# Where a decoder layer's mask and bias rows are loaded, and in which order the engines take up their work

## The chip, the cores and the metric

The kernel runs on all 8 cores of one Trainium2 chip. The batch is split: each core computes 2 of the 16 sequences, alone, with no traffic between cores. The metric is the device time of the slowest core, in microseconds. A core's engines are TensorE (PE in the rows), VectorE (DVE), ScalarE (ACT), GpSimd (POOL) and SyncE (SP), whose queue here only issues transfers.

## What is computed

Each sequence has 128 positions and width 256; there are 16 heads of 16. Three parts follow one another, each with a residual and a layer norm. Cut to what matters:

```python
def layer(x, ctx, mask):                     # x, ctx: (16, 128, 256); mask: (16, 128) of bool
    # 1: causal self-attention; bq, bk, bv, bo are added, bo and bv as rows over all positions
    Xn = layernorm(x) * ln_g + ln_b
    A = softmax(where(causal, (Xn @ Wq + bq) @ (Xn @ Wk + bk).T / 4, -inf))
    x = layernorm(x + A @ (Xn @ Wv + bv) @ Wo + bo)
    # 2: cross-attention to ctx; only keys whose mask is True count
    h = rmsnorm(x) * norm_w
    A = softmax(where(mask, (h @ wq.T) @ (ctx @ wk.T).T / 4, -inf)); A = nan_to_num(A)
    x = layernorm(x + sigmoid(h @ wg.T) * ((A @ (ctx @ wv.T)) @ wo.T))
    # 3: 8 experts of inner width 64, the best two of each position weighted by combine, and a shared one
    h = gelu(x @ wd + bd) * combine
    ffn = h @ wu + combine @ bu + gelu(x @ ws_d.T + bs_d) @ ws_u.T + bs_u
    return layernorm(x + ffn)
```

## The kernel before

One core works on its two sequences b = 0 and 1 in turns: while one of them waits for VectorE or ScalarE, TensorE works on the other. There is no scheduler; each engine runs the list that is written for it, in that order, and engines wait for each other by semaphores. So the order of the lines at the end of each engine's block is the order of the work.

Loads are issued by SyncE, one behind the other, each with a semaphore of its own: x of batch 0, query weights, x of batch 1, key and value weights, the context, the cross-attention's key and value weights, the mask twice (`mask_u`: both sequences' 256 bytes broadcast to 128 partitions; `maskc_u`: two bytes for each partition, the mask turned to columns), the output weights, then `row_bc`: three bias rows (bo, bs_u, bv) broadcast to 128 partitions, 384 KB in the destination. Behind these come the weights of the later stages. ScalarE issues one load, `vecs`, with the biases that are needed as columns.

TensorE first runs twelve warm-up products that read only constants (`keep_clock`, L686), then puts the causal mask of batch 0 into the score banks S (`causal_a`, L738), turns the normalized x, and projects. A softmax takes two passes: products of high halves give each head's maxima (`maxima`, L476 on VectorE), these are turned and subtracted (L751, L773), and then the full scores go through the exponential on ScalarE (`weights`, L344) in two halves. `attend` (L782, L788) multiplies the exponentials with ones, for the sums, and with the values.

The first attention product of batch 0 (`attend_a(0)`) waits for: the exponentials; GpSimd's `drop_later_keys` (L253), which zeroes future keys in the first half; the value bias, which GpSimd adds in `value_bias` (L247) from `row_bc`; and the masked copy of the cross values by ScalarE (`values_b`, L330), since these lie in the bank that the sums will take. GpSimd also adds bo to x (`residual_a`, L228) and bs_u to the second norm's output (`residual_c`, L233), and multiplies the cross-attention's ones by the mask (`counted_keys`, L239).

`masks` on VectorE (L575 to L586) makes of the mask bytes: columns `valid`, `counted` (all keys where none is valid) and `key_bias` for the exponential, and rows `mask_bf`, which TensorE multiplies by a tile `drop` of large negative numbers to keep masked keys out of the maxima (`masked_b`, L854).

In the expert stage TensorE alternates the two sequences: router logits, four expert products (`down`, L895), the shared one (`shared_down`, L903), the routing weights spread over partitions (`spread`, L916) and turned (`turn_comb`, L927), the residual and the up products into one bank (`residual_c`, `up_shared`, `up`; L943, L935, L950). VectorE ends with statistics and norm of batch 0, then of batch 1; each norm needs one power from GpSimd (`rstd`, L221). SyncE stores each output.

## Time and profile before

| what | value |
|---|---|
| median of 3 runs | 72.64 us (71.41 to 74.38) |
| the profiled execution's own time | 72.19 us |
| its spans, first to last instruction, by core | 68.2 to 69.9 us; the page is that of core 3, the slowest |
| TensorE, products | 56.6 us busy, 81% of the span, 646 instructions |
| VectorE | 43.0 us, 61%, 110 instructions |
| ScalarE | 21.8 us, 31% |
| GpSimd | 14.8 us, 21% |
| chain that ended last, by engine | PE 37%, DVE 19%, DMA 17%, SPq 7%, POOL 6% |
| by line | DMA row_bc<-in_rows 17%, SPq L190 7%, nm L476 6%, GA L782 6% |
| VectorE's idle time before `masks` | 2.6 us, for maskc_u |
| GpSimd's idle time before the value bias | 10.7 us, for row_bc |

The chain is followed back from the last instruction: at each step to what released it. Its shares say what the end of this one core hung on, in this one execution. A share of busy time is an average over stages that have different limits, and the time of the kernel is that of the slowest core, which need not be held up by what holds the next one.

### The profile page before, as it was taken

Reading aid. Unit: us, or ns where it says so; the run is one execution under the profiler, and the core shown is the slowest. Engines: PE = TensorE matmul, PEld = TensorE weight load, DVE = VectorE, ACT = ScalarE, POOL = GpSimd, SP = SyncE. Lnnn points to the kernel's source line nnn. Section 1 sums busy time; section 2 is a strip of 40 time slices with the busy share of each in tenths; the row PEclk is TensorE's granted clock in tenths of the full one; section 3 lists DMA queues with packets and bytes.
Section 4 is the critical chain, followed back from the end, with each engine's and each line's share of the span. In section 5 each row is a group of like instructions: output and inputs, shape, how many; then the busy total and the mean of one; then the engine's idle time right before and its main releaser. Section 6 shows DMA issues by size and latency. Waiting matters only on the chain.

```text
span 69.9 us, 1612 instructions; the slowest of 8 cores (68.2 to 69.9 us)
## 1 busy us (share of the span) xinstructions
PE 56.6 (81%) x646; PEld 42.2 (60%) x646; DVE 43.0 (61%) x110; ACT 21.8 (31%) x46; POOL 14.8 (21%) x38
## 2 busy tenths in 40 slices
PE   3996999999279998696985994963999999999600
PEld 1342989786058756574853764642798779988300
DVE  4635449706609985379968499955488773534530
ACT  2802242357310223800037400059703620190000
POOL 5932000000794007600034000034000060003030
PEclk9999999999999999999999999999999999999996
DMA  0958950049994000000000000000000000000102
GB/s 0 244 85 214 328 186 14 1 158 407 410 395 167 23 0 5 0 0 0 0 0 9 0 0 0 0 9 0 0 0 0 0 0 0 0 9 0 68 7 75
DMA packets 2822, 4.92 MB, mean 70 GB/s; under 512 B 768, under 2 KB 1408, under 8 KB 2816
## 3 DMA queue, kind: packets, MB, share of 16 engines
q1 hardware_dynamic: 2672, 4.83, 21.7%
q8 instruction: 5, 0.08, 0.5%
q10 hardware_dynamic: 144, 0.01, 0.2%
q14 instruction: 1, 0.01, 0.0%
HBM read 4.57 MB, written 0.26 MB: 69 GB/s over the span
## 4 chain that ended last, share of the span: by engine, by line
PE 37%; DVE 19%; DMA 17%; SPq 7%; POOL 6%; issue 5%; ACT 4%; POOLq 1%; DVEq 1%
DMA row_bc<-in_rows 17%; SPq L190 7%; DVE nm L476 6%; PE GA L782 6%; PE GA L895 5%; DVE rec L482 5%; PE GB L663 3%; ACT e L344 3%; PE GA L950 3%; PE GB L788 2%; PE GA L669 2%; POOL rs_r L221 2%; PE GA L663 2%; PE S L764 2%; DVE x L434 2%
## 5 line engine op out<-in xcount | busy, mean ns | idle before, releaser
L476 DVE TENSOR_REDUCE nm<-S 128x16 bf16<-128x2048 f32 x4 | 9.1, 2286 | 1.0 <-PE S L723 0.9
L482 DVE RECIPROCAL rec<-GA 128x256 f32<-128x256 f32 x4 | 7.0, 1757 | 3.8 <-PE GA L782 3.8
L339 ACT ACTIVATE nmt<-GB 128x128 bf16<-128x128 bf16 x4 | 1.1, 280 | 15.0 <-PE GB L751 15.0
L686 PE MATMUL S<-warm_bf 128*128 128x512 bf16 x12 | 4.1, 516 | 1.1 <-DVE warm_bf L593 1.1
L344 ACT ACTIVATE e<-S,key_bias 128x1024 f32<-128x1024 f32 x4 | 4.2, 1111 | 1.5 <-PE S L773 1.5
L221 POOL TENSOR_TENSOR rs_b<-mv_b,neg_half 128x1 f32<-128x1 f32 x2 | 1.1, 548 | 16.6 <-DVE mv_b L431 16.6
L344 ACT ACTIVATE e<-S 128x1024 f32<-128x1024 f32 x4 | 3.9, 1022 | 1.8 <-PE S L773 1.8
L895 PE MATMUL GA<-t,wdn 128*128 128x128 f32 x32 | 4.1, 277 | 0.0
L895 PEld LDWEIGHTS GA<-t,wdn 128*128 128x128 f32 x32 | 4.0, 192 | 0.1
L247 POOL TENSOR_TENSOR v_a<-v_a,row_bc 128x256 f32<-128x256 f32 x2 | 1.4, 724 | 10.7 <-DMA row_bc<-in_rows 10.7
L782 PE MATMUL GA<-e,den_a 128*32 128x256 f32 x32 | 2.1, 385 | 1.8 <-POOL e L253 1.8
L221 POOL TENSOR_TENSOR rs_r<-mv_r,neg_half 128x1 f32<-128x1 f32 x2 | 1.1, 547 | 11.2 <-DVE mv_r L492 11.2
L686 PEld LDWEIGHTS S<-warm_bf 128*128 128x128 bf16 x12 | 1.4, 126 | 3.3 <-issue 1.9
L471 DVE TENSOR_SCALAR q_b<-GB,parity 128x256 f32<-128x256 f32 x4 | 1.8, 479 | 2.6 <-PE GB L663 2.6
L663 PE MATMUL GB<-t,wb 128*128 128x128 f32 x16 | 2.3, 286 | 1.2 <-DVE t L464 1.2
L377 ACT ACTIVATE h<-GA,vecs 128x128 f32<-128x128 f32 x8 | 2.3, 368 | 2.8 <-PE GA L895 2.8
L669 PE MATMUL GB<-wb,o_t 128*128 128x256 f32 x8 | 2.2, 401 | 1.1 <-DVE o_t L485 1.1
L663 PEld LDWEIGHTS GB<-t,wb 128*128 128x128 f32 x16 | 1.9, 191 | 1.7 <-issue 0.9
L221 POOL TENSOR_TENSOR rs_c<-mv_c,neg_half 128x1 f32<-128x1 f32 x2 | 1.1, 548 | 8.5 <-DVE mv_c L431 8.5
L663 PE MATMUL GB<-t,wa 128*128 128x128 f32 x16 | 2.2, 281 | 0.6 <-ACT t L310 0.6
L782 PE MATMUL GA<-e,den_b 128*32 128x256 f32 x32 | 2.1, 385 | 0.6 <-ACT e L344 0.6
L782 PEld LDWEIGHTS GA<-e,den_a 128*32 128x32 f32 x32 | 0.8, 109 | 2.8 <-POOL e L253 2.3
(164 smaller groups left out, 131.0 us busy)
## 6 DMA issues: line engine op xcount, KB each, us to landing
wb<-in_wb SPq DMA_DIRECT2D x2, 512.0 KB, 10.7
wa<-in_wa SPq DMA_DIRECT2D x3, 256.0 KB, 5.5
wdn<-in_wdn SPq DMA_DIRECT2D x1, 584.0 KB, 10.1
wup<-in_wup SPq DMA_DIRECT2D x1, 512.0 KB, 9.1
row_bc<-in_rows SPq DMA_DIRECT2D x1, 384.0 KB, 11.8
x_in<-in_x SPq DMA_DIRECT2D x2, 128.0 KB, 3.1
c_t<-in_ctx SPq DMA_DIRECT2D x1, 256.0 KB, 5.9
wo_a<-in_wo_a SPq DMA_DIRECT2D x1, 256.0 KB, 11.5
```

Source lines behind the costliest of these rows:

```text
L190: sp.dma_start(dst, src).then_inc(loaded, 16)
L221: gp.tensor_tensor(rs[b][:, :], mv[b][:, 1:2], neg_half[:, 0:1], ALU.pow).then_inc(rs_ok[b], 1)
L344: ac.activation(e[b][:, 2 * j:2 * j + 2, :, :, :].rearrange("p r c a q -> p (r c a q)"), S[:, 2 * j:2 * j + 2, :, :, :].rearrange("p r c a ...
L377: last = ac.activation(h[b][:, j, :], GA[b][:, j * P:(j + 1) * P], ACT.Gelu, bias=bd_col[:, j:j + 1])
L476: v.tensor_reduce(nm[b][:, :, 0:HP], S[:, :, :, :, :].rearrange("p r c a k -> p r (c a) k"), op=ALU.max, axis=AX.X, negate=True).then_inc( ...
L482: v.reciprocal(rec[b][:, :], GA[b][:, 0:HALF]).then_inc(rec_ok[b], 1)
L663: last = mm(dst, w[:, k, m * P:(m + 1) * P], src[:, k, :], start=(k == 0), stop=(k == KC - 1))
L669: last = mm(dst, src[:, k, :], w[:, k, :], start=(k == 0), stop=(k == KC - 1))
L686: mm(bank(r).rearrange("p (n k) -> p n k", k=P), warm_bf[:, :], warm_bf[:, :].unsqueeze(1).to_broadcast([P, 4, P]), start=True, stop=True)
L782: last = mm(chunks(GA[b][32 * r:32 * r + 32, 0:HALF]), den[:, a:a + 2, :].rearrange("p a d -> p (a d)"), e[b][:, r, :, a, :], start=(a == ...
L895: last = mm(GA[b][:, j * P:(j + 1) * P], wdn[:, k, j * P:(j + 1) * P], t3[b][:, k, :], start=(k == 0), stop=(k == KC - 1))
L950: last = mm(up_bank(b), hc[b][:, j, :], wup[:, j, :], start=False, stop=(j == EC - 1))
```

## The change

- The mask is loaded once, as its two rows of 128 bytes, by four small transfers that ScalarE issues: to partitions 0, 32, 64 and 96 of a tile that VectorE has set to zero. `masks` works on 128 columns instead of 256. Rows and counted rows are turned to columns by two products of TensorE with 2 columns each (`mask_columns`), and VectorE reads the columns from PSUM. The tile `drop` is gone; `head_row`, which has ones in one row of each group, takes its place in `masked_b`, and the large number goes into `mask_bf`.
- `row_bc` holds two rows (bo, bv), 256 KB in the destination, and is issued behind the value weights, before the context.
- The third bias, bs_u, is a row of the shared up weights, against a row of ones in `hs`. GpSimd's two additions (`x2_b`) are gone, and `residual_c` multiplies x2 itself.
- The lists of all engines are reordered; VectorE takes the last statistics of both sequences before either last norm. Some semaphores are merged.

TensorE between the scores of batch 0 and its output projection. Names: e exponentials, den_a ones for the sums, v_a values, c_t context, wb cross weights, wa self weights. Before, then the change:

```order
L773 MATMUL S<-nmt,head_row 128x128 x16
L669 MATMUL GA<-wb,c_t 128x256 x2
L669 MATMUL GA<-wa,t_1 128x256 x2
L738 MATMUL S<-causal,identb 128x512 x4
L782 MATMUL GA<-e,den_a 32x256 x8
L788 MATMUL GB<-e,v_a 32x128 x16
L663 MATMUL GA<-c_t,wb 128x128 x4
```

```order
L783 MATMUL S<-nmt,head_row 128x128 x16
L699 MATMUL GB<-identb,mask_rows 128x2 x2
L669 MATMUL GA<-wb,c_t 128x256 x2
L669 MATMUL GA<-wa,t_1 128x256 x2
L792 MATMUL GA<-e,den_a 32x256 x8
L798 MATMUL GB<-e,v_a 32x128 x16
L746 MATMUL S<-causal,identb 128x512 x4
L731 MATMUL S<-k_a,q_a 128x128 x16
```

Two mask products are new; the causal mask of batch 1 went from before the attention product to behind it, and one cross projection (the values' of batch 1, `GA<-wb,c_t`) has left this stretch.

ScalarE around batch 1's first exponentials (e); v_b is the masked copy of cross values, k_b that of cross keys, nmt the turned maxima. Before, then the change:

```order
L335 ACTIVATE k_b<-GA 128x256
L339 ACTIVATE nmt<-GB 128x128
L330 ACTIVATE v_b<-GA,valid 128x8x2x16
L344 ACTIVATE e<-S 128x1024 x2
L339 ACTIVATE nmt<-GB 128x128
L351 ACTIVATE gate<-GA 128x256
```

```order
L316 ACTIVATE v_a<-GA 128x8x2x16
L332 ACTIVATE nmt<-GB 128x128
L328 ACTIVATE k_b<-GA 128x256
L337 ACTIVATE e<-S 128x1024 x2
L323 ACTIVATE v_b<-GA,valid 128x8x2x16
L332 ACTIVATE nmt<-GB 128x128
```

The cross keys' copy went behind the turned maxima, and the cross values' copy of batch 1 behind the exponentials.

TensorE in the expert stage, batch 0. comb is the routing weights, hs the shared inner values, hc the weighted expert values. Before, then the change:

```order
L895 MATMUL GA<-t_0,wdn 128x128 x4
L903 MATMUL GB<-t_0,wdn 64x128 x2
L669 MATMUL GB<-wb,o_t 128x256 x2
L895 MATMUL GA<-t_0,wdn 128x128 x4
L916 MATMUL GB<-identf,comb 64x128 x8
L927 MATMUL S<-identf,comb 8x128
L943 MATMUL GA<-x_b,identf 128x256
L935 MATMUL GA<-wsu,hs 128x256
L675 MATMUL GA<-identf,x_1 128x128
```

```order
L907 MATMUL GA<-t_0,wdn 128x128 x8
L669 MATMUL GB<-wb,o_t 128x256 x2
L915 MATMUL GB<-t_0,wdn 64x128 x2
L939 MATMUL S<-identf,comb 8x128
L954 MATMUL GA<-x_0,identf 128x256
L928 MATMUL GB<-identf,comb 64x128 x8
L947 MATMUL GA<-wsu,hs 128x256
L675 MATMUL GA<-identf,x_1 128x128
L675 MATMUL GB<-identf,x_1 128x128
L954 MATMUL S<-x_1,identf 128x256
```

All eight expert products now come together; the shared one stands behind the cross output, the turned routing weights and the residual before the spread ones, and the residual of batch 1 before the first up product.

On GpSimd the order after the second `rs_x` is now: `x_bo` of batch 0, value bias, `den_b`, dropped keys, `x_bo` of batch 1, `den_b`, the two powers of batch 0, and only then value bias and dropped keys of batch 1.

```diff
             load(wa[:, 2], wa_in[:, 2], wv_ld)
+            load(row_bc[:, :, :].rearrange("p a n -> p (a n)"), rows_in.to_broadcast([P, 2 * D]), rows_ld)
             load(c_t[:, :, :, :], ctx_in, c_ld)
             load(wb[:, 2:4], wb_in[:, 2:4], wkv_ld)
-            load(mask_u8[:, :, :].rearrange("p b k -> p (b k)"), mask_rows_in.to_broadcast([P, NB * P]), mask_ld)
-            load(maskc_u8[:, :], mask_cols_in, mask_ld)
             load(wo_a[:, :, :], wo_a_in, woa_ld)
-            load(row_bc[:, :, :].rearrange("p a n -> p (a n)"), rows_in.to_broadcast([P, 3 * D]), rows_ld)
             load(wb[:, 0:2], wb_in[:, 0:2], wqg_ld)
...
             rstd(0, mv_x, rs_x, vex_ok, rsx_ok)
             rstd(1, mv_x, rs_x, vex_ok, rsx_ok)
+            residual_a(0)
             value_bias(0)
+            counted_keys(0)
             drop_later_keys(0)
+            residual_a(1)
+            counted_keys(1)
+            rstd(0, mv_r, rs_r, ver_ok, rsr_ok)
+            rstd(0, mv_a, rs_a, vea_ok, rsa_ok)
             value_bias(1)
-            residual_a(1)
-            residual_a(0)
-            rstd(0, mv_r, rs_r, ver_ok, rsr_ok)
-            counted_keys(0)
-            rstd(0, mv_a, rs_a, vea_ok, rsa_ok)
             drop_later_keys(1)
             rstd(1, mv_r, rs_r, ver_ok, rsr_ok)
             rstd(1, mv_a, rs_a, vea_ok, rsa_ok)
-            counted_keys(1)
             rstd(0, mv_b, rs_b, veb_ok, rsb_ok)
-            residual_c(0)
             rstd(1, mv_b, rs_b, veb_ok, rsb_ok)
-            residual_c(1)
...
             act.dma_start(vecs[:, :], cols_in).then_inc(vec_ld, 16)
-            act.wait_ge(fill_ok, 1)
+            act.wait_ge(fill_ok, 2)
+            for r in range(NR):
+                act.dma_start(mask_u8[32 * r:32 * r + NB, :], mask_in).then_inc(mask_ld, 16)
+            act.wait_ge(fill_ok, 3)
...
             keys_b(0)
+            turned_maxima(0, 0)
             keys_a(1)
-            turned_maxima(0, 0)
             weights(0, 0, 0)
             weights(0, 0, 1)
             values_b(0)
             values_a(1)
+            turned_maxima(0, 1)
             keys_b(1)
-            turned_maxima(0, 1)
-            values_b(1)
             weights(0, 1, 0)
             weights(0, 1, 1)
+            values_b(1)
             turned_maxima(1, 0)
             gate_b(0)
             weights(1, 0, 0)
             weights(1, 0, 1)
+            gate_b(1)
             turned_maxima(1, 1)
-            gate_b(1)
             weights(1, 1, 0)
             last_weights()
-            shared_inner(0)
             share_of_two(0)
             inner(0)
             turned_weights(0)
+            shared_inner(0)
             turned_x2()
...
             def masks():
 
-                dve.wait_ge(mask_ld, 32)
-                v.tensor_copy(mask_f[:, :, :], mask_u8[:, :, :])
-                v.tensor_copy(valid[:, :], maskc_u8[:, :])
-                dve.drain()
-                v.tensor_reduce(mask_any[:, :], mask_f[:, :, :], op=ALU.max, axis=AX.X)
+
+                dve.wait_ge(mask_ld, 16 * NR)
+                v.tensor_copy(mask_f[:, :], mask_u8[:, :])
+                v.tensor_copy(mask_rows[:, 0, :], mask_u8[:, :])
+                dve.drain()
+                v.tensor_reduce(mask_any[:, :], mask_f[:, :], op=ALU.max, axis=AX.X)
                 dve.drain()
                 v.tensor_scalar(none_valid[:, :], mask_any[:, :], -1.0, 1.0, ALU.mult, ALU.add)
                 dve.drain()
-                v.tensor_tensor(counted[:, :], valid[:, :], none_valid[:, :], ALU.max)
-                for b in range(NB):
-                    v.tensor_scalar(mask_bf[:, b, :], mask_f[:, b, :], none_valid[:, b:b + 1], 1.0, ALU.max, ALU.subtract)
-                dve.drain()
-                v.tensor_scalar(key_bias[:, :], counted[:, :], -BIG, BIG, ALU.mult, ALU.add).then_inc(keys_ok, 1)
+                v.tensor_scalar(mask_rows[:, 1, :], mask_f[:, :], none_valid[:, :], None, ALU.max)
+                dve.drain()
+                v.tensor_scalar(mask_bf[:, :], mask_rows[:, 1, :], 1.0, -BIG, ALU.subtract, ALU.mult).then_inc(mask_ok, 1)
+
+            def mask_columns():
+
+                dve.wait_ge(cols_mm, 1)
+                v.tensor_copy(valid[:, :], GB[1][:, 0:NB])
+                v.tensor_copy(counted[:, :], GB[1][:, NB:2 * NB])
+                v.tensor_scalar(key_bias[:, :], GB[1][:, NB:2 * NB], 1.0, -BIG, ALU.subtract, ALU.mult).then_inc(keys_ok, 1)
...
             statistics_c(0)
+            statistics_c(1)
             norm_c(0)
-            statistics_c(1)
             norm_c(1)
...
                 turn((GA[b], GB[b]), xn[b]).then_inc(t1_mm[b], 1)
+
+            def mask_columns():
+
+                pe.wait_ge(mask_ok, 1)
+                pe.wait_ge(qa_sb[1], 1)
+                for i in range(2):
+                    last = mm(GB[1][:, i * NB:(i + 1) * NB], mask_rows[0:32, i, :], identb[0:32, 0:NB], start=True, stop=True)
+                last.then_inc(cols_mm, 1)
...
-                    pe.wait_ge(keys_ok, 1)
-                    pe.wait_ge(fill_ok, 2)
+                    pe.wait_ge(mask_ok, 1)
+                    pe.wait_ge(rows_ok, 1)
                 pe.wait_ge(e_ok[1 - b], job(b, NJ - 1))
                 for r in range(NR):
                     g = slice(32 * r, 32 * r + 32)
-                    mm(every_head(r), drop[g, :], mask_bf[g, b, :].unsqueeze(1).to_broadcast([32, 4, P]), start=True, stop=False,
+                    mm(every_head(r), head_row[g, b, :], mask_bf[g, :].unsqueeze(1).to_broadcast([32, 4, P]), start=True, stop=False,
...
             key_b(0)
             turn_maxima(0, 0)
             scores(0, 0)
+            mask_columns()
             value_b(0)
             value_a(1)
+            attend_a(0)
             causal_a(1)
-            attend_a(0)
+            maxima_a(1)
+            residual_a(0)
             key_b(1)
-            maxima_a(1)
-            value_b(1)
-            residual_a(0)
             out_a(0)
             turn_maxima(0, 1)
             scores(0, 1)
             turn_xr(0)
+            value_b(1)
             query_b(0)
+            masked_b(0)
             attend_a(1)
-            masked_b(0)
             maxima_b(0)
+            gate_b(0)
             residual_a(1)
-            gate_b(0)
             out_a(1)
             turn_maxima(1, 0)
             scores(1, 0)
@@ -993,32 +1005,32 @@
             attend_b(0)
             masked_b(1)
             maxima_b(1)
+            gate_b(1)
             out_b(0)
-            gate_b(1)
             turn_maxima(1, 1)
             scores(1, 1)
             turn_x2(0)
             attend_b(1)
             logits(0)
             down(0, (0, 1))
+            down(0, (2, 3))
+            out_b(1)
             shared_down(0)
-            out_b(1)
-            down(0, (2, 3))
-            spread(0)
             turn_comb(0)
             residual_c(0)
+            spread(0)
             up_shared(0)
             turn_x2(1)
+            residual_c(1)
             up(0, 0)
+            logits(1)
+            down(1, range(EC))
             up(0, 1)
-            logits(1)
-            up(0, 2)
-            down(1, range(EC))
-            turn_comb(1)
             spread(1)
             shared_down(1)
+            turn_comb(1)
+            up(0, 2)
             up(0, 3)
-            residual_c(1)
             up_shared(1)
             up(1, 0)
             up(1, 1)
...
-        ("mask_rows", mask.reshape(CORES, 1, NB * P)),
-        ("mask_cols", mask.reshape(CORES, NB, P).transpose(0, 2, 1)),
+        ("mask", mask.reshape(CORES, NB, P)),
...
-        ("rows", np.concatenate([A(L0_attn_bo), A(L0_ffn_bs_u), A(L0_attn_bv)])[None]),
+        ("rows", np.concatenate([A(L0_attn_bo), A(L0_attn_bv)])[None]),
...
-        ("wsu", np.concatenate([A(L0_ffn_ws_u).T, A(L0_ffn_bu), np.zeros((P - BD - NE, D), np.float32)])),
+        ("wsu", np.concatenate([A(L0_ffn_ws_u).T, A(L0_ffn_bu), A(L0_ffn_bs_u)[None], np.zeros((P - BD - NE - 1, D), np.float32)])),
```


## Rows read from the trace of the kernel before

**Rows 1.** The view of all cores: span and mean granted clock

```profile
core 0: 69.5 us, clock 0.992
...
core 1: 68.2 us, clock 1.000
...
core 3: 69.9 us, clock 0.992
```

**Rows 2.** Chain of waits, core 3: start us, us, what

```profile
5.98 11.82 DMA row_bc<-in_rows
...
17.88 0.72 POOL v_a L247
...
18.60 1.06 POOL e L253
...
19.70 1.07 PE GA L782 x16
```

**Rows 3.** Chain of waits, core 0

```profile
16.60 1.92 PE GA L669 x8
...
18.53 0.86 PE S L738 x4
```

**Rows 4.** Timeline, core 0: start us, us, engine, line, what [idle before <-releaser]

```profile
15.02 0.68 DVE L575 CAST mask_f<-mask_u 128x256 f32<-128x256 uint8 x1
...
16.64 1.94 ACT L344 ACTIVATE e<-S 128x1024 f32<-128x1024 f32 x2 [0.73 <-PE S L773]
...
17.21 0.17 DVE L586 TENSOR_SCALAR key_bias<-counted 128x2 f32<-128x2 f32 x1
...
17.74 1.10 POOL L253 TENSOR_SCALAR_AFFINE_SELECT e<-e 128x1024 f32<-128x1024 f32 x1 [2.20 <-ACT e L344]
...
18.47 0.48 ACT L330 ACTIVATE v_b<-GA,valid 128x256 f32<-128x256 f32 x1
...
19.32 1.07 PE L782 MATMUL GA<-e,den_a 128*32 128x256 f32 x16
```

**Rows 5.** Timelines of cores 0 and 3: the warm-up products

```profile
1.12 5.30 PE L686 MATMUL S<-warm_bf 128*128 128x512 bf16 x12 [1.12 <-DVE warm_bf L593]
...
1.12 4.14 PE L686 MATMUL S<-warm_bf 128*128 128x512 bf16 x12 [1.12 <-DVE warm_bf L593]
```

**Rows 6.** Timeline, core 3, 23 to 30 us: batch 1's first maxima to its attention product

```profile
23.13 2.29 DVE L476 TENSOR_REDUCE nm<-S 128x16 bf16<-128x2048 f32 x1
...
25.67 0.43 DVE L426 BATCH_NORM_STATS2 parts<-GA 128x6 f32<-128x256 f32 x1 [0.25 <-PE GA L810]
...
27.48 1.94 ACT L344 ACTIVATE e<-S 128x1024 f32<-128x1024 f32 x2 [1.09 <-PE S L773]
...
29.83 1.07 PE L782 MATMUL GA<-e,den_a 128*32 128x256 f32 x16
```

**Rows 7.** Timeline, core 3: a load issued by ScalarE

```profile
0.80 0.40 ACTq L300 DMA_DIRECT2D vecs<-in_vectors  x1
```

**Rows 8.** Timeline, core 4: first and last step of the mask arithmetic

```profile
13.74 0.28 DVE L575 CAST mask_f<-mask_u 128x256 f32<-128x256 uint8 x1
...
15.54 0.17 DVE L586 TENSOR_SCALAR key_bias<-counted 128x2 f32<-128x2 f32 x1
```

**Rows 9.** Cross-key weights on core 0: landing, and TensorE's first use

```profile
DMA to landing us min/median/max: 8.5/8.5/8.5
...
13.65 0.97 PEld L663 LDWEIGHTS GA<-c_t,wb 128*128 128x128 f32 x8
```

**Rows 10.** Busy time by stretch, core 3; last columns: clock, DMA share, GB/s

```profile
12.00:14.00 2.00, 2.00 (x19) 1.56 (x21) 1.58 (x3) 0.66 (x3) 0.00 (x0) 1.00 0.03 4
...
16.00:18.00 2.00, 1.88 (x9) 0.95 (x7) 1.54 (x8) 1.07 (x2) 0.12 (x1) 1.00 1.02 400
```

**Rows 11.** Busy time by stretch, core 3, the expert stage

```profile
50.70:65.80 15.10, 15.00 (x115) 12.78 (x112) 9.18 (x35) 4.31 (x15) 1.82 (x3) 1.00 0.01 1
```

**Rows 12.** Timeline, core 3, the last output

```profile
67.23 0.54 DVE L434 TENSOR_SCALAR o_out<-S,mv_c,rs_c 128x256 f32<-128x256 f32 x1 [0.66 <-POOL rs_c L221]
```

More of the change, by code:

```diff
@@ L69, in decoder_layer @@
         later = sb("later", [P, P], BF16)
-        drop = sb("drop", [P, P], BF16)
         head_of = sb("head_of", [P, HP])
@@ L115, in decoder_layer @@
         o_t = each("o_t", [P, KC, P])
-        y_b, z_b, gate, x1, xr, x2, x2_b, o_out = (each(n, [P, D]) for n in (
-            "y_b", "z_b", "gate", "x1_", "xr", "x2_", "x2_b", "o_out"))
+        y_b, z_b, gate, x1, xr, x2, o_out = (each(n, [P, D]) for n in (
+            "y_b", "z_b", "gate", "x1_", "xr", "x2_", "o_out"))
         parts = sb("parts", [P, 4, NB, 12])
@@ L605, in _ @@
                 v.memset(nm[b][:, :, :], 0.0)
-                last = v.memset(hs[b][:, :], 0.0)
+                last = v.memset(hs[b][:, :], 1.0)
             last.then_inc(fill_ok, 1)
@@ L611, in _ @@
             v.reduce_sum(parity[:, :], identf[:, :].rearrange("p (r a d) -> p a r d", a=2, d=DH), axis=AX.XY)
-            v.memset(drop[:, :], -BIG / 32).then_inc(fill_ok, 1)
             statistics_x(0)
```

44 lines of the change are left out of this document (23 added, 21 removed).

## The prediction

> **What bounds the kernel now.** I read the spans of all cores first [rows 1], since the time is that of the slowest core: core 3 with 69.9 us, core 0 with 69.5, core 1 with 68.2. The profiled execution took 72.19 us, so 2.3 us lie around the slowest span. The median of the three runs shown is 72.64; the sum below is made against 72.19.
>
> Then the chain of waits of core 3 [rows 2]. It starts with the broadcast load of the three bias rows: issued at 5.98 us, landed 11.82 us later, at 17.8. GpSimd adds the value bias (0.72), drops the later keys of batch 0 (1.06), and at 19.70 TensorE begins the first attention product. The reader is to see a transfer, not arithmetic, at the head of that chain. But core 3 is one of eight. On core 0 the same chain view shows TensorE itself in this place [rows 3]: two projections from 16.60 to 18.53, then the causal mask of batch 1 for 0.86, then the attention product; its timeline puts that product at 19.32 [rows 4]. No bias row is waited for there. It is almost as late as core 3 because it began late: the twelve warm-up products took 5.30 us on core 0 and 4.14 on core 3 [rows 5]. So two different things hold the two slowest cores, and only one of them is a load.
>
> **The first attention product: the sum.** The bias rows (now two) are issued before the context (sixth instead of eleventh), so on core 3 the wait for it [rows 2] goes; their value bias then follows ScalarE's copy of the values, long before 15 us. On TensorE the causal mask of batch 1 now stands behind the attention product. What is late next is ScalarE: the two exponentials, then the masked value copy. On core 0 they start at 16.64, and the value copy runs from 18.47 for 0.48, ending at 18.95; GpSimd's drop of later keys ends at 17.74 + 1.10 = 18.84, just before it [rows 4]. With 0.03 us for the hand-over I put the product at 18.98 instead of 19.32: **0.34 us gained on core 0**. Core 3 runs the same work from a start at least 1.16 us earlier, by its shorter warm-ups, so without its late load its product stands at 18.98 - 1.16 = 17.8 or before, instead of 19.70: 1.9 us gained there, or more. The slowest core is then core 0 with 69.5 - 0.34 = 69.16, against 69.9: **0.74 us in all**. Booking 1.9 us for the kernel would be reading one core's chain as the kernel's.
>
> **Is it kept until the next stage?** On core 3 the maxima of batch 1 take 23.13 to 25.42, and the statistics begin at 25.67, 0.25 later, because the output projection was late [rows 6]. Projections for the cross keys are now split around that projection and the value one comes behind the turned activations, so 0.25 goes there. It comes back: counted from the end of the maxima, the second attention product stood at 29.83 - 25.42 = 4.41 us. Now ScalarE's value copy of batch 1 stands behind the exponentials, which end 29.42 - 25.42 = 4.00 after the maxima; with a copy of 0.48 less the overlap of 0.1 seen on core 0 [rows 4], that is again about 4.4. So 0.34 stays 0.34, no more. From there to the expert stage the order on VectorE is unchanged and it has no idle time to gain.
>
> **The mask.** Removed: a 128-row broadcast and a two-byte-per-row load. Added: four transfers issued by ScalarE. One issue took 0.40 [rows 7], so 1.6 us ahead of a table load that is needed only by the first normalized copy; nothing, bounded by 0.5 if issues take twice that. The mask arithmetic of VectorE starts at 15.02 on core 0 and reached its last step at 17.21 [rows 4], on core 4 at 13.74 and 15.54 [rows 8]: 2.2 and 1.8 us. Half the width and one more dependent step leave about 1.6. Now TensorE waits for it, between the scores, which end at 16.60 on core 0 [rows 3], and the two projections: 15.02 + 1.6 = 16.62, so a wait of nearly nothing, or 0.6 by core 0's own 2.2. Two 2-column products and their latency are not in the trace; between nothing and the 0.86 of four 512-column ones [rows 3] I take 0.25, nearer the small end for their size. Queued behind that are the two projections, ending at 18.53, while the attention product waits until 18.98 anyway: 0.45 of cover. Taken: 0; upper bound 0.6 + 0.25 - 0.45 = 0.4. GpSimd's small denominator product now precedes the drop and also waits for the keys; 0.11 of slack (18.84 against 18.95) covers it only if the keys are ready in time, which is the same condition.
>
> **The order of the loads.** The bias rows, 256 KB, now precede context and cross-key weights. On core 0 the latter landed 8.5 us after an issue at 3.6, at 12.1, and TensorE wanted them at 13.65 [rows 9]: 1.55 of cover. One issue (0.40 [rows 7]) and 256 KB at 400 GB/s [rows 10] (0.6), or at half that rate (1.3), add 1.0 to 1.7. Taken: 0; bound 0.15. Core 3's queue moved 4 GB/s from 12 to 14 us with loads outstanding [rows 10]: the tiny mask packets, or the broadcast? This case cannot say; the mask loads stood ahead of the weights that then arrived, so I lean to them. The Trainium skill, "DMA: Bandwidth & Descriptors", section "Specifications", says that packets under 512 B are handled as read-modify-write, well below line rate. By that rule the masks are the culprit and no stall is left; by the other reading it moves ahead of the cross-key weights (rival 3). The same page, section "Rules for kernel authors", speaks against cutting the mask in four: transfers under 64 KB are mostly overhead. No row here shows four in a row; at its roughly 2 us each (section "Latency and other measured facts"), an estimate, they would be in by 10 us, before the mask work.
>
> **The expert stage.** From 50.70 to 65.80 TensorE was busy 15.00 of 15.10 us [rows 11]. The new order removes no product there, only two GpSimd additions that nothing waited for, so at most 0.1 can be gained. The spread of the routing weights now waits for the shared branch's activation, which ScalarE does behind the four expert ones and the turned weights. Of TensorE only one residual product lies between (a quarter of the two projections' 1.92 [rows 3], 0.48), against two copies of up to 0.48 [rows 4] on ScalarE: a hole of 0.3 to 0.5, with fewer small ones after. Taken: 0; bounds -0.1 and +0.3.
>
> **The end.** VectorE's first output now waits behind the second statistics. It fits into the wait for GpSimd's last power: the last output started after 0.66 us of idle time and takes 0.54 [rows 12]. Both stores then go out together; 128 KB at 400 GB/s [rows 10] is 0.3. Taken: 0; bound +0.3.
>
> Sum: 72.19 - 0.74 = **71.4 us**. With the bounds taken one or two at a time its own range is 71.1 to 72.1.
>
> **The rivals.**
> 1. *Only the late load mattered (22%).* Core 0's long warm-up may be this execution's chance. Where all cores begin like core 1, the late bias rows alone set the time before, and after it core 1's 68.2 - 0.34 + 2.3 = 70.2 us remains. For it: core 0 and 3 differ by 1.16 in the warm-up without any cause in the program. Against it: the slowest of eight is rarely a lucky one.
> 2. *Given back (16%).* The mask wait on TensorE, the hole in the expert stage and the crowded stores come at their bounds: 71.45 + 0.3 + 0.3 or so, 72.1 us. For it: each is a new wait on a busy engine.
> 3. *Slower: the broadcast stalls what TensorE needs (12%).* If the stall [rows 10] belongs to the broadcast of one row to 128 partitions, it now comes before the context and cross-key weights. Core 0's cover is 1.55 us; a stall of core 3's size (the 2 us with hardly any traffic [rows 10] and as much again at its edges, 3 to 4) leaves TensorE waiting about 2 us at the cross-key projection, with the maxima and everything else behind: 71.4 + 2.0 = 73.4. It decides from a delay of 2.3 us, where the gain of 0.74 is eaten.
> 4. The forecast, 50%.
>
> **Numbers.** 2% is about what a measurement of this kernel can tell from no change; from the median of 72.64 it is reached at 71.2, from 72.19 at 70.7. All of rival 1 and a quarter of the forecast (13%) are faster than that: 35%. Two thirds of rival 3 are slower: 8%. The rest, 57%, is within. The range takes in rival 1, the forecast and rival 2 with their bounds, 70.0 to 72.6; rival 3 lies mostly outside.
>
> **What would show it.** In the changed profile: bias rows landed before 12 us on every core; the first attention product begun right behind ScalarE's value copy, and the causal mask after it; no DMA wait at the cross-key projection; TensorE idle under 0.3 us before the two mask products; statistics of batch 0 right behind the maxima of batch 1; a hole before the spread of the routing weights; both stores within 0.7 us. I am wrong if TensorE waits for the mask over 0.45 us, if the cross-key weights are late, or if the slowest core after it is still one whose load is late.

## The result, and the profile after

The change made the kernel slower: 74.78 us as the median of four runs (74.26 to 75.41), against 72.17 for the kernel before beside it; the ratio is 1.043, 95% interval 1.023 to 1.063. The forecast was 71.4, and its range ended at 72.6. With several kernels, the one before among them, the cores of one die or both have mean clocks of 0.81 to 0.85 in some executions; these, and executions over 1.5% above the fastest of their kernel, are left out of all ratios.

The view of all cores of the changed kernel, which answers to [rows 1]: span and mean granted clock of TensorE.

```profile
core 0: 72.7 us, clock 0.930
core 1: 70.0 us, clock 0.992
...
core 4: 73.6 us, clock 0.954
core 5: 69.1 us, clock 0.992
core 6: 71.9 us, clock 0.976
```

Not every value below 1 is a loss: on cores 1, 2, 3, 5 and 7 here, and on all eight before, the clock was 1.00 until TensorE had done its last product and went to a half only then, at 66 us or later. That alone gives the means of 0.98 to 0.99. The means of cores 0, 4 and 6 come from half clocks in the midst of the work.

The profiled execution took 75.41 us; the page is that of core 4. Its rows of busy tenths for TensorE and of the clock, and its chain by line:

```profile
PE   3999799299699999999459994559999989999800
...
PEclk9999999999999999999999999995555999999999
...
DMA wb<-in_wb 14%; PE GA L907 7%; DVE nm L469 6%; PE GA L792 6%; DVE rec L475 5%; PE S L774 4%; ACT e L337 4%; SPq L189 4%; PE GB L798 4%; PE GB L663 3%; PE GA L663 3%; PE GA L961 2%; PE S L669 2%; PE GB L928 1%; PE GB L669 1%
```

Two things are to be seen. The bias rows, first in the chain before with 17%, are gone, and the cross-key weights `wb` stand in their place with 14%. And TensorE's busy time is 60.8 us where the page before had 56.6, though it has only two instructions more, because for four slices its granted clock was a half, the 1.2 GHz level and not the 2.4 one.

TensorE's timeline on core 0 shows where the clock fell (columns as in [rows 4]); GB from o_t is the output projection, GA from t the gate projection that now stands ahead of it, GB from nm the turned maxima.

```profile
40.45 1.13 PE L669 MATMUL GA<-wb,t 128*128 128x256 f32 x4
41.58 1.10 PE L669 MATMUL GB<-wb,o_t 128*128 128x256 f32 x4
43.69 0.23 PE L761 MATMUL GB<-identb,nm 128*128 128x128 bf16 x1 [1.01 <-DVE nm L469]
43.85 1.15 PE L774 MATMUL S<-q_b,k_b 32*128 32x256 f32 x16
44.81 0.40 PE L783 MATMUL S<-nmt,head_row 32*128 32x128 bf16 x16
46.36 0.48 PE L675 MATMUL GA<-identf,x 128*128 128x128 f32 x1 [1.14 <-DVE x L427]
46.62 0.42 PE L675 MATMUL GB<-identf,x 128*128 128x128 f32 x1
47.43 1.94 PE L792 MATMUL GA<-e,den_b 128*32 128x256 f32 x16 [0.38 <-ACT e L337]
49.14 1.93 PE L798 MATMUL GB<-e,v_b 128*32 128x128 f32 x32
```

The same place before, on core 3:

```profile
42.92 1.10 PE L669 MATMUL GB<-wb,o_t 128*128 128x256 f32 x4 [1.06 <-DVE o_t L485]
43.86 1.03 PE L669 MATMUL GA<-wb,t 128*128 128x256 f32 x4
45.03 0.23 PE L751 MATMUL GB<-identb,nm 128*128 128x128 bf16 x1
...
47.71 0.33 PE L675 MATMUL GA<-identf,x 128*128 128x128 f32 x1 [1.15 <-DVE x L434]
...
48.77 1.07 PE L782 MATMUL GA<-e,den_b 128*32 128x256 f32 x16 [0.63 <-ACT e L344]
```

TensorE waits about 1.0 us once in both. Before, the wait stood ahead of the output projection, and the gate projection filled the time until the maxima were ready. Now the gate projection fills the first wait, and the hole stands ahead of the turned maxima, with only 1.5 us of work (43.69 to 45.22) between it and the next hole of 1.14, and 0.38 to come; before, 3.6 us lay between the two (42.92 to 46.56). The idle time did not grow; it moved together. The clock by stretch on core 0 (columns as in [rows 10]):

```profile
42.00:43.00 1.00, 0.68 (x4) 0.25 (x2) 1.00 (x1) 0.00 (x1) 0.00 (x0) 1.00 0.00 0
43.00:44.00 1.00, 0.31 (x5) 0.25 (x9) 0.96 (x2) 0.05 (x1) 0.00 (x0) 1.00 0.00 0
44.00:45.00 1.00, 1.00 (x31) 0.87 (x32) 0.85 (x2) 0.23 (x1) 0.00 (x0) 1.00 0.08 16
45.00:46.00 1.00, 0.22 (x16) 0.04 (x4) 0.31 (x2) 0.74 (x1) 0.55 (x1) 0.95 0.00 0
46.00:47.00 1.00, 0.64 (x2) 0.29 (x2) 0.30 (x1) 1.00 (x2) 0.00 (x0) 0.50 0.00 0
...
52.00:56.00 4.00, 4.00 (x19) 3.91 (x19) 1.59 (x10) 0.62 (x3) 0.00 (x0) 0.50 0.00 0
56.00:60.00 4.00, 3.69 (x30) 2.49 (x29) 2.20 (x7) 1.44 (x6) 0.55 (x1) 0.98 0.00 0
```

The clock is 0.50 from just before 46 to 56 us, while TensorE is fully busy from 48 on, and the product of exponentials and ones (`den_b`) takes 1.94 us where it took 1.07 in the rows of core 3 above. Core 5 had the same holes (1.01, 1.14, 0.63) in the same execution and kept its clock, at 69.1 us.

The load, on two cores. First core 4's chain of waits, then TensorE's timeline on core 6:

```profile
4.09 10.57 DMA wb<-in_wb
...
14.71 1.16 PE GA L663 x8
```

```profile
14.62 1.94 PE L663 MATMUL GA<-c_t,wb 128*128 128x128 f32 x8 [1.90 <-DMA wb<-in_wb]
```

The cross-key weights landed 7.3 to 10.6 us after an issue at 4.1, and cores 1, 3, 4 and 6 waited 0.98 to 1.90 us for them. On core 6 the clock was at a half behind this wait, from just before 15 us to 18, and not later; cores 1, 3 and 4 kept theirs behind the same wait. So two places of the changed kernel can cost clock: this one, and the holes behind 42 us on cores 0 and 4.

### The profile page after: what moved, and what is told of

It reads as the page before. It is cut to its first block, busy times and chain, and to the rows that moved or that the text cites. A ratio compares the mean times of both kernels' runs of the same rounds, so it can differ in the third digit from the quotient of the medians.

```text
span 73.6 us, 1619 instructions; the slowest of 8 cores (69.1 to 73.6 us)
## 1 busy us (share of the span) xinstructions
PE 60.8 (83%) x648; PEld 44.6 (61%) x648; DVE 42.2 (57%) x111; ACT 21.8 (30%) x46; POOL 13.5 (18%) x36
## 4 chain that ended last, share of the span: by engine, by line
PE 48%; DVE 16%; DMA 14%; issue 6%; ACT 6%; SPq 4%; POOL 2%; POOLq 1%; DVEq 1%
DMA wb<-in_wb 14%; PE GA L907 7%; DVE nm L469 6%; PE GA L792 6%; DVE rec L475 5%; PE S L774 4%; ACT e L337 4%; SPq L189 4%; PE GB L798 4%; PE GB L663 3%; PE GA L663 3%; PE GA L961 2%; PE S L669 2%; PE GB L928 1%; PE GB L669 1%
## 5 line engine op out<-in xcount | busy, mean ns | idle before, releaser
L686 PE MATMUL S<-warm_bf 128*128 128x512 bf16 x12 | 5.0, 601 | 1.1 <-DVE mask_u L593 1.1
L907 PE MATMUL GA<-t,wdn 128*128 128x128 f32 x32 | 5.8, 355 | 0.0
L907 PEld LDWEIGHTS GA<-t,wdn 128*128 128x128 f32 x32 | 5.4, 262 | 0.0
L332 ACT ACTIVATE nmt<-GB 128x128 bf16<-128x128 bf16 x4 | 1.1, 276 | 13.8 <-PE GB L761 13.8
L663 PE MATMUL GA<-c_t,wb 128*128 128x128 f32 x16 | 2.2, 281 | 1.5 <-DMA wb<-in_wb 1.5
L218 POOL TENSOR_TENSOR rs_r<-mv_r,neg_half 128x1 f32<-128x1 f32 x2 | 1.1, 548 | 12.4 <-DVE mv_r L485 12.4
L663 PEld LDWEIGHTS GA<-c_t,wb 128*128 128x128 f32 x16 | 2.0, 191 | 1.7 <-DMA wb<-in_wb 1.6
L798 PE MATMUL GB<-e,v_b 128*32 128x128 f32 x64 | 3.0, 345 | 0.0
L798 PEld LDWEIGHTS GB<-e,v_b 128*32 128x32 f32 x64 | 2.5, 138 | 0.4
```

What stands on the lines that cost most here:

```text
L218: gp.tensor_tensor(rs[b][:, :], mv[b][:, 1:2], neg_half[:, 0:1], ALU.pow).then_inc(rs_ok[b], 1)
L663: last = mm(dst, w[:, k, m * P:(m + 1) * P], src[:, k, :], start=(k == 0), stop=(k == KC - 1))
L686: mm(bank(r).rearrange("p (n k) -> p n k", k=P), warm_bf[:, :], warm_bf[:, :].unsqueeze(1).to_broadcast([P, 4, P]), start=True, stop=True)
L798: last = mm(GB[b][32 * r:32 * r + 32, c * P:(c + 1) * P], v_[b][:, NR * c + r, a:a + 2, :].rearrange("p a d -> p (a d)"), e[b][:, r, c, a, :],
L907: last = mm(GA[b][:, j * P:(j + 1) * P], wdn[:, k, j * P:(j + 1) * P], t3[b][:, k, :], start=(k == 0), stop=(k == KC - 1))
```

## The experiments

Fourteen kernels ran, one of them twice, in four groups, each beside the kernel before on its chip. The first measure is in how many executions at least one core showed a mean clock of 0.90 to 0.98; this is called a fall here. It does not say where in the kernel the clock fell; that is known for the profiled executions alone. The kernel before had a fall in 23 of 74, the change in 4 of 4. Time is the median over the executions in which all cores had a mean clock above 0.98, where there are any. The ratio of the change is from executions with falls, since it had no others.

| kernel | rows early | gate early | holes filled | falls | us without a fall | ratio |
|---|---|---|---|---|---|---|
| before | no | no | no | 23 of 74 | 71.85 | 1 |
| change | yes | yes | no | 4 of 4 | none | 1.043 |
| gate late | yes | no | no | 7 of 11 | 72.04 | 1.006 |
| rows late | no | yes | no | 6 of 6 | none | none |
| both undone, twice | no | no | no | 0 of 10 | 71.06, 71.14 | 0.990, 0.991 |
| hole filled | no | yes | yes | 0 of 7 | 71.16 | 0.989 |
| change, filled | yes | yes | yes | 2 of 10 | 71.89 | 1.000 |

**Taking the change apart.** "Gate late" puts the gate projection of batch 1 back behind the output projection (and behind the turned maxima on ScalarE); "rows late" issues the bias rows behind the cross-key weights; the third does both.

```diff
-            gate_b(1)
             out_b(0)
+            gate_b(1)
             turn_maxima(1, 1)
```

> The changed kernel, with one pair put back on TensorE and ScalarE: the cross output product of batch 0 stands again ahead of the gate product of batch 1. Theory A (TensorE's clock): the change gathered TensorE's idle time before and behind the last scores in two holes of over 1 us each, with no product between gate and turned maxima; the granted clock then falls to half from about 46 to 56 us and costs 3 to 4 us on the core where it does. With the pair put back no core shows a fall there, and the time is 72.0 to 72.8 us; what stays is late cross-key weights on some cores. Theory B (late cross-key weights alone make it slow): nothing changes, 74.3 us, and cores at a clock of 0.95 or less are still seen.

Measured: ratio 1.0055 (1.0003 to 1.0107), from the three executions of 72.0 to 72.7 us; the two others in which no core was below 0.90 took 74.9 and 75.4. The loss can be small with this one line back, but the falls do not go, as had been expected: 7 of 11 executions had one. In the profiled one it is core 6 (0.963). Its cross-key weights landed after 9.4 us, it waited 1.03 for them, and its clock was at a half from 48.6 to 52 us, behind holes of 1.06, 1.14 and 0.63 placed as in the kernel before.

```diff
-            load(row_bc..., rows_ld)
             load(c_t[:, :, :, :], ctx_in, c_ld)
             load(wb[:, 2:4], wb_in[:, 2:4], wkv_ld)
+            load(row_bc..., rows_ld)
```

> The changed kernel with the two bias rows issued behind the cross-key and cross-value weights instead of ahead of the context. Theory B (the load order makes it slow): TensorE no longer waits for cross-key weights (1.5 to 3 us on four cores of the changed kernel's profile), the time is 71.5 to 72.3 us. Theory A (the clock falls behind the last scores): the wait goes as well, but in most runs some core still shows a clock of 0.95 or less, and the time stays at 73.5 to 74.5 us.

Measured: 74.62 us, every execution with a fall, four of eight cores at 0.929 in the profiled one. The weights landed after 7.2 to 8.0 us, so no load was late, and all six falls of the profiled execution began at 45 to 47 us. The falls need no late load.

> The changed kernel with both put back: bias rows behind the cross-key weights, and the output product ahead of the gate product. If A and B together are the whole loss, 71.0 to 71.8 us, the first forecast of 71.4 or a little more, and all cores at a clock of 0.985 or more. If the masks by four transfers, TensorE's wait for them or the new expert order cost something, over 72 us with no clock fall.

Measured: 71.07 us, ratio 0.9895 (0.9856 to 0.9934). The rest of the change is a gain, and the kernel with both undone is faster than either. Run again later, with five rounds:

> The kernel with both undone, again, in more runs: is 71.07 us (0.9895 of the kernel before) repeated, and do runs with a core at a clock under 0.98 turn up? Theory A allows a few, since its TensorE order around the last scores is that of the kernel before, where the same thing happened in some runs of 74 us.

Measured: 71.14, ratio 0.9912 (0.9882 to 0.9943), no fall.

**The swap alone, in the kernel before:** the same diff in the other direction.

> The kernel before with one edit: on TensorE and ScalarE the gate product of batch 1 goes ahead of the cross output product of batch 0, as in the changed kernel. Theory A: the clock falls on some core in most runs, 73.5 to 74.5 us against 72.2. Theory B: no difference, 72.2 us; nothing waits for either product.

Measured: 75.45 us (74.59 to 80.12) against 71.96, every execution with a fall. TensorE's timeline on core 0 is that of the change, with the same holes of 1.01, 1.15 and 0.38 us:

```profile
43.89 0.23 PE L751 MATMUL GB<-identb,nm 128*128 128x128 bf16 x1 [1.01 <-DVE nm L476]
...
47.63 1.94 PE L782 MATMUL GA<-e,den_b 128*32 128x256 f32 x16 [0.38 <-ACT e L344]
```

**The holes filled.** If the hole is the cause, work that computes nothing must cure it. To "rows late", four products of constants, 512 columns each, are added in the free half of GB behind the output projection; what they write is overwritten.

```diff
             gate_b(1)
             out_b(0)
+            fill_hole(4)
             turn_maxima(1, 1)
```

> The changed kernel with bias rows behind the cross-key weights; the gate product stays ahead of the output product as in the change, but four products of 512 columns that read only constants stand between the output product and the turned maxima of batch 1, about 0.9 us of work into the hole of 1.0 us there. Their results are overwritten. If it is TensorE's idle time that lets the clock fall, no core shows a fall at 46 to 57 us and the time is 71.0 to 71.5 us, as with both undone (71.07). If it is the order of the two products themselves (through ScalarE or VectorE), falls remain: 73.5 to 74.7 us.

Measured: 71.17 us, ratio 0.9894 (0.9863 to 0.9925), no fall. The timeline on core 0:

```profile
41.84 1.03 PE L693 MATMUL GB<-warm_bf 128*128 128x512 bf16 x4
43.01 0.23 PE L767 MATMUL GB<-identb,nm 128*128 128x128 bf16 x1
...
46.75 1.07 PE L798 MATMUL GA<-e,den_b 128*32 128x256 f32 x16 [0.63 <-ACT e L337]
```

The turned maxima start with no wait, and the attention product takes 1.07. The same in the kernel before:

> The kernel before with the gate projection of batch 1 ahead of the output projection (75.45 alone) and four constant products of 512 columns behind the output projection, in the hole of 1.01 us that the swap leaves ahead of the turned maxima. Theory H (the loss is the clock that falls after holes of 1.01, 1.15 and 0.38 us close together): no core's clock falls behind 45 us and the time is that of before, 71.7 to 72.2. Rival (the swap itself delays the output projection or the maxima): it stays above 73.

Measured: 72.00 over all, 71.64 without falls, ratio 0.9969 (0.9921 to 1.0017), falls in 2 of 11 where the bare swap had them in 6 of 6. Where no core falls, the swap costs nothing that can be measured.

**The price of the loads.** First the bias rows ahead of the context in the kernel before:

> The kernel before with its three bias rows issued behind the value weights, ahead of the context (TensorE's first output projection waits for its weights by itself). Nothing else is changed. If the place of that load is what makes cross-key weights late in the changed kernel, they land 2 us or more later on some cores (9 to 11 us after issue instead of 6.6 to 8.5), TensorE waits up to 2 us for them, and the time is 72.5 to 73.5 us. If it is only the missing mask loads or the shorter issue queue that made them late, it is 71.5 to 72.2 us, with the wait for the bias rows gone.

Measured: ratio 1.0264 (1.017 to 1.0358), a fall in all four, so it says nothing of the load without the clock. Only core 6 waited for the weights in the profiled one, 1.02 us, and its clock fell at 49 us, with a span of 71.3. Landing took 7.5 to 9.6 us from issue, less than the 9 to 11 expected on some cores. This kernel has no gate swap: with "gate late" it shows that the place of this load brings falls by itself. Then the change itself with both holes filled, which leaves the loads' place as the difference to "hole filled":

> The changed kernel with its load order and its gate order, and four products of constants in each of the two holes around the last scores. The clock is then out of play at 46 to 57 us, and what is left is the price of the bias rows ahead of the context: cores that wait 1 to 3 us for cross-key weights, and their clock at 15 to 18 us. Expected 71.8 to 73.0 us, against 71.1 with the bias rows behind. If the load order costs nothing by itself, 71.1 to 71.3.

Measured: 71.94, ratio 1.0003 (0.9969 to 1.0037). Without a fall 71.89 against 71.16: the order of the loads costs 0.7 us. ("Gate late" against "both undone" gives 1.0, from two executions only.) On core 3, its slowest with 70.1:

```profile
14.37 1.16 PE L663 MATMUL GA<-c_t,wb 128*128 128x128 f32 x8 [1.23 <-DMA wb<-in_wb]
```

The change is thus 74.8 = 71.1 + 0.7 for the load + 3.0 for the clock, where the 3.0 is what is left when the other two are taken off. It takes in every fall, not only those of the gate swap: 2 of the 10 executions with both holes filled still had one, at 0.976, and took 73.9. How the 3.0 divides between the swap and the load was not measured.

**The expert stage.** Both undone, and the expert stage of TensorE and `shared_inner(0)` on ScalarE in the old order:

> The kernel with both undone, with TensorE's order of the expert stage, and ScalarE's place of the shared activation of batch 0, as in the kernel before. The prediction booked 0 with bounds -0.1 and +0.3 for the new order. If the new order costs by its hole ahead of the spread weights, the time falls to 70.8; if it gains, it rises to 71.4; 71.07 otherwise.

Measured: 0.9885 (0.9815 to 0.9956), against 0.9895 and 0.9912: worth nothing that can be measured.

**The causal mask, and a cast that is slowed.** Both undone, and the causal mask of batch 1 again ahead of the attention product:

```diff
-            attend_a(0)
             causal_a(1)
+            attend_a(0)
```

> The kernel with both undone (71.07 us), with the causal mask of batch 1 put back ahead of the first attention product. By the prediction's first term it starts 0.3 us later after the exponentials (2.7 us behind their start instead of 2.44) and the time rises by 0.2 to 0.4 us, to 71.4. If the gain of 0.9 us over the kernel before comes from elsewhere (the loads, the late cores), the time stays at 71.1.

Measured: 73.78 us as the median of all eleven; the ratio, 0.9999 (0.9946 to 1.0052), is from the three without a fall (71.66 to 71.96). Falls in 8 of 11, though the edit touches nothing of TensorE's order behind 22 us. Core 1 of it, then core 1 of "both undone":

```profile
47.48 1.20 PE L792 MATMUL GA<-e,den_b 128*32 128x256 f32 x16 [0.63 <-ACT e L337]
48.44 1.95 PE L798 MATMUL GB<-e,v_b 128*32 128x128 f32 x32
```

```profile
48.01 1.07 PE L792 MATMUL GA<-e,den_b 128*32 128x256 f32 x16 [0.63 <-ACT e L337]
48.90 1.06 PE L798 MATMUL GB<-e,v_b 128*32 128x128 f32 x32
```

The holes before them are the same (1.06, then 1.14 or 1.15 and 0.63); the work lies half a microsecond apart. That alone does not decide it: core 6 of "gate late" began the same product at 48.06, as core 1 of "both undone" did at 48.01, behind the same holes, and fell. To price the place without falls, four constant products went behind the last scores, into the hole of 1.14, with and without the old place:

> Both undone and the causal mask of batch 1 ahead of the first attention product (73.8 us median, 71.66 at best, clock at half from 48 us on two cores of its profile), plus four products of constants behind the scores of batch 1, in the hole of 1.1 us ahead of the turned output. If TensorE's idle time behind these scores is what the clock fell on, no core falls and the time is 71.3 to 71.6 us, so that the place of the causal mask is worth 0.3 us and no more. If the falls have another cause, the median stays over 73 us.

> Both undone, plus four products of constants behind the last scores. Both undone alone gave 71.07 us in four runs with no fall, so 71.0 to 71.2 here; if the median with more runs of the unfilled kernel is higher than this one's, the marginal hole is still open there.

Measured: 71.77 (no fall in 10), and 71.09, ratio 0.9884 (0.9832 to 0.9936). So 0.68 for a place that the prediction priced at 0.34. From the start of the exponentials to the first attention product it took 2.44 to 2.45 us on all cores of the change, 2.91 to 2.92 on four cores of the slower kernel here, and 3.15 to 4.03 on the four others. On those four a cast was stretched, as VectorE's and GpSimd's timelines on core 7 show:

```profile
14.34 0.72 POOL L225 TENSOR_TENSOR x_bo<-x_in,row_bc 128x256 f32<-128x256 f32 x1 [6.22 <-DMA row_bc<-in_rows]
14.38 0.77 DVE L569 CAST mask_f<-mask_u 128x128 f32<-128x128 uint8 x1
15.02 0.73 POOL L239 TENSOR_TENSOR v_a<-v_a,row_bc 128x256 f32<-128x256 f32 x1
15.07 0.77 DVE L570 CAST mask_rows<-mask_u 128x128 bf16<-128x128 uint8 x1
```

```profile
17.11 0.20 PE L705 MATMUL GB<-identb,mask_rows 32*128 32x2 bf16 x2 [1.15 <-DVE mask_bf L578]
```

A cast takes 0.22 us alone; each of these began 0.04 or 0.05 us behind a row addition of GpSimd and ended 0.09 behind it, and TensorE then waited 1.15 for the mask. The Trainium skill, "SBUF — State Buffer", section "Who interferes with whom", says that a cast of VectorE that uses both ports and a GpSimd instruction exclude each other, and that the one issued first holds the ports for its whole length; the trace agrees. The test moves the casts ahead of the first maxima, where GpSimd is idle:

```diff
             queries_a(0)
+            mask_casts()
             maxima(0, 0)
             queries_a(1)
             masks()
```

> Both undone, and VectorE's two casts of the mask bytes moved from behind the second queries to ahead of batch 0's maxima, where it idles 0.95 us for the scores on every core and GpSimd works on nothing. In the run with both undone (profile of the second time) the two casts took 0.63 and 0.77 us instead of 0.22 each on cores 1 and 6, where GpSimd's row additions ran beside them, and TensorE then waited 0.95 and 1.02 us for mask_bf. Theory S (the two engines slow each other there): the casts take 0.22 each on every core, no wait for mask_bf above 0.1 us remains, and where such a core was the slowest up to 0.5 us goes: 70.7 to 71.1. Rival (the slow casts sit on cores that are not the slowest, or the wait is hidden by ScalarE's value copy): 71.1 unchanged.

> Causal mask of batch 1 first, four constant products behind the last scores, and the casts moved as above. The same kernel with the casts in their old place took 71.77 against 71.1 for the causal mask behind the attention product, 0.65 where the prediction had 0.34; on three of its eight cores the casts were stretched and TensorE waited 0.37, 0.42 and 1.15 for mask_bf, with the causal mask behind that in the way of the attention product. Theory: that is the excess, and this kernel takes 71.4 to 71.5, that is 0.3 to 0.4 above the one before it. Rival: the causal mask costs its full 0.65 whatever the casts do: 71.75.

The second of these also has the constant products behind the last scores. Measured: a median of 71.13 over four executions, ratio 0.9884 (0.9813 to 0.9955), and with the causal mask first 71.26 over six, 0.9930 (0.9892 to 0.9968), against 1.0004 (0.997 to 1.0039) with the casts late. All casts took 0.22, as on core 0 of the first:

```profile
10.70 0.22 DVE L568 CAST mask_f<-mask_u 128x128 f32<-128x128 uint8 x1
```

The largest wait for the mask in the first is 0.22 us. So the excess went with the casts. Not all of it was their stretching: with the casts early the attention product stands 2.68 or 2.69 us behind the exponentials on the six cores that kept full clock, 0.24 more than with the causal mask behind it, while with the casts late it was 0.48 more even where they took 0.22. Moving them also took two steps out of the mask's way to TensorE. The place itself is worth 0.24 us by the timelines, 0.13 by the two medians and 0.33 by the two ratios, whose intervals allow anything from nothing to 0.9: the predicted 0.34 is of the right size, no more can be said.

Moving the casts alone shows no gain over "both undone" (0.9884 against 0.9895 and 0.9912, within the intervals). In the second profile of "both undone" the two cores with stretched casts were the slowest, at 69.4 us, but the next had 69.3.

## Why the prediction was wrong

The failed steps are the order of the loads, taken at 0 and worth 0.7 us, and a term that the sum lacks: TensorE's clock, about 3.0 us, behind the gate swap and behind late weights.

**The first attention product: right in what it waits for, its size a little too large.** On core 5 of the changed kernel, which kept its clock:

```profile
16.42 1.94 ACT L337 ACTIVATE e<-S 128x1024 f32<-128x1024 f32 x2 [0.72 <-PE S L783]
...
18.24 0.48 ACT L323 ACTIVATE v_b<-GA,valid 128x256 f32<-128x256 f32 x1
...
18.86 1.07 PE L792 MATMUL GA<-e,den_a 128*32 128x256 f32 x16 [0.31 <-ACT v_b L323]
```

It starts right behind ScalarE's value copy, as forecast, 2.44 us after the exponentials where core 5 before had 2.68. The hand-over took 0.14, not the 0.03 of the sum, so the gain is 0.24 and not 0.34. Nothing waits there for the bias rows, though on cores 3 and 4 they landed at 12.4 and 12.0 us and not before 12 as forecast.

**"So 0.34 stays 0.34", and "from there to the expert stage the order on VectorE is unchanged and it has no idle time to gain": here it failed.** The sentence is true of VectorE, whose statistics of batch 0 start behind the maxima with no wait (24.54 on core 5). But the step looked at VectorE only. On TensorE the diff swaps two lines, the hole ahead of the output projection goes behind it, and the change has its falls. The rows to ask were TensorE's, with their waits in brackets, and the clock beside them. The traces before could not have given the price: the 0.992 of [rows 1] is the half clock behind the last product, and no core of that execution lost any in the midst of its work. The 74.38 among the three runs before may have been a fall; its clocks are not on record. The recorded rows show neither the holes nor what they can cost.

**The mask: its size was right for the change, its danger was not seen.** TensorE waited at most 0.23 us ahead of the mask products and these took 0.20. But [rows 4] show the cast at 0.68 us and [rows 8] at 0.28, and I took both for granted. The difference is the row addition of GpSimd, which ran from 14.81 to 15.54 on core 0 and began on core 4 only at 16.62. Where the rows land late, as in "both undone", the same casts made TensorE wait up to 1.02 us, over the 0.45 that I had named as the mark.

**The order of the loads: mis-sized.** Taken at 0 with a bound of 0.15, it costs 0.7 us. The reasoning took the cover of core 0, 1.55 us, and added the issue and the bytes, 1.0 to 1.7. From [rows 9]'s landing at 12.1 this gave 13.8 at most; in the changed kernel core 0 kept its 12.1, and four others had the weights at 14.3 to 14.7, where the same four had them at 10.2 to 11.0 before. So the broadcast delays what follows it by more than its bytes, on some cores and not on others.

The question that the prediction left open, broadcast or tiny mask packets, can be answered in part. In the changed kernel and "gate late", with the broadcast ahead, exactly the cores whose weights were late moved only 68 to 100 GB/s from 8 to 10 us. In "rows late" and both profiles of "both undone" every core moved over 240 there, and on six cores of these 24 the stretch with 78 to 115 came at 10 to 12 us. The slow stretch thus goes where the broadcast goes, with the mask loads in another queue throughout. It is not quite that of [rows 10], though: there the DMA engines were idle (share 0.03), here their share was 0.49 to 1.06. The rule on packets under 512 B, which the prediction took from the Trainium skill, "DMA: Bandwidth & Descriptors", section "Specifications", and leaned to, does not account for a stretch that moves with the broadcast.

Rival 3 named the mechanism and the place; its 12% was too little. Its price of 2.0 us is nearly three times the 0.7 that the load alone costs, and it had no clock in it, so its 73.4 lies near the result partly by luck.

**The expert stage and the end: right.** TensorE's hole ahead of the spread of the weights was 0.31 us, as named, and the old order in its place changes nothing that can be measured. Both stores are issued together, and the last output starts after 0.24 us of waiting.

What is left without the two failed steps is "both undone": 71.1 against the forecast 71.4. The difference is the starting point. The sum began at 72.19, while the kernel before has 71.85 in executions without a fall; against that the gain is 0.6 to 0.8 us, and the forecast had 0.74. That it fits so well is in part luck: the first term gave 0.24 and not 0.34, and the bias rows are not as early there as in the change. What the rest of the gain comes from was not tested by itself.

## What to carry to other kernels

Idle time that is moved has a price of its own on TensorE: when an order is changed, list its waits before and after with the distance between them, and read the granted clock of every core by stretches of time, since a mean of 0.99 can be nothing but the clock behind the last product. Constant products in the hole are the test, and mostly the cure. And a load that is moved ahead of others is to be priced by the worst of the cores, not by bytes and by one core's cover.

## What the runs showed of the hardware

- Three waits of TensorE of 1.01, 1.14 and 0.38 to 0.63 us within 4.8 us: every one of the 16 executions of the three kernels that have them showed a fall, on 1 to 6 of the 8 cores. In the three profiled executions the clock was at a half for 3 to 10 us from 45 to 50 us on, mostly of full work (core 6 of the change fell elsewhere, behind its load). Cores with a mean clock of 0.93 have spans of 72.1 to 73.4 us, those above 0.98 have 67.7 to 70.7. Waits of 1.02, 0.28 and 0.52 us within 3.8 us, which core 0 of the change had at 33 to 37 us, brought no fall. The Trainium skill, "TensorE: Matmul & The Clock Gate", section "HAM oscillation — how this bites in real kernels", tells of a long wait for a load between two groups of products as what lets the clock fall. Core 6 of the change, behind 1.90 us of waiting for weights, is like that, while core 1 kept its clock behind 1.82. Behind 40 us no run here shows such a wait: the holes end on VectorE and ScalarE, and none was longer than 1.2 us.
- Whether a core falls is not set by its holes alone: core 5 kept its clock with those of core 0, and the causal mask's place, an edit at 19 us that leaves the holes as they are and changes when they come, took falls from 0 of 10 executions to 8 of 11. What sets it in the end stays open. That filling a hole takes most falls away is shown: from 6 of 6 executions to 0 of 7, from 6 of 6 to 2 of 11, from 8 of 11 to 0 of 10, and with both holes from 4 of 4 to 2 of 10.
- A broadcast of rows to 128 partitions, 256 KB in the destination, put weights issued behind it 0.4 to 3.8 us later, differently on each core, with nothing else in the loads changed (the change against "rows late", "gate late" against "both undone", one execution of each).
- VectorE's cast of bytes took 0.77 instead of 0.22 us beside a row addition of GpSimd.
